# A query, key and value stage rewritten between an expert layer and a scan: unrolled, other block order, smaller rings

### Which function is being tuned?

```python
x = x + 0.5 * ffn(layernorm(x))            # ffn1
# attention: b = 8, l = 512, d = 256, H = 2 heads of 128
x_n = layernorm(x)
qkv = silu(x_n @ W_qkv)                    # (8, 512, 768)
q, k = q / (norm(q) + 1e-5), k / (norm(k) + 1e-5)
lr = softplus(x_n @ W_lr + b_lr + BASE_LR_INV)   # 6 rates a row
w0n, w1n, w2n = norms of the columns of w0, w1, w2
for chunk in 8 chunks of 64 rows:          # the scan
    gate, hb = k @ w0, k @ w2
    ...                                    # gradients, two Newton-Schulz steps
    w0, w1, w2 = renormalized(w + step)
    o = silu(q @ w0) * (q @ w2) @ w1
x = x + rmsnorm(o) @ W_proj
x = x + 0.5 * ffn(layernorm(x))            # ffn2
```

### What does the change do?

The loop over block pairs is unrolled. The blocks are taken in the order 4, 0, 2, 6, 1, 3, 5, 7. Block 4 is normalized in ffn1's last dense block, and its normalized rows stay on the chip. Rows and cols are buffered in rings of 6 and 4 tiles, and each tile is stored by itself. Exp and Ln run once for all 32 tiles, in the last block; the rates stay on the chip, and the scan reads each tile's from there by a transfer of its own. The lengths of the fast weights are taken in blocks 3 to 5 and their root in the last. The scan's first chunk of each unit is loaded during qkv. The weights are loaded first, with a semaphore apart from the bias; the wait for the pick table is put at its first use.

```diff
+QKV_ORDER = (4, 0, 2, 6, 1, 3, 5, 7)
+    R_ROWS, R_COLS = 6, 4
+        rows = sb("rows", [P, R_ROWS, QKV])
+        cols = sb("cols", [P, R_COLS, QKV])
...
 # ffn1, GpSimd: after fetch(RT - 2)
+            def root_of_handed():
+                pool.wait_ge(var_ready, NB + NS_ + 1)
+                nc.gpsimd.tensor_tensor(rstd[:, :], var_eps[:, :], t.minus_half[:, 0:TPB], ALU.pow)\
+                    .then_inc(rstd_ready, 1)
...
 # ffn1, VectorE: bn_stats, bn_aggr, + EPS in moments_of_handed, then
+            def normalize_handed():
+                dve.wait_ge(rstd_ready, NB + NS_ + 1)
+                for tt in range(TPB):
+                    own.done(V.tensor_scalar(xn[:, tt, :], x_in[:, HANDED % 2, tt, :], mean_var[:, tt, 0:1],
+                                             rstd[:, tt:tt + 1], ALU.subtract, ALU.mult))
+                own.settle()
-                {}]
+                {4: [(moments_of_handed,)], 14: [(normalize_handed,)]} if first else {}]
...
 # qkv, the order of TensorE and ScalarE
+        def in_turn(products, transposes, prepare):
+            products(0)
+            products(1)
+            for i in range(NBLK):
+                g, more = i * TPB, i + 1 < NBLK
+                products(g + 2)
+                transposes(g)
+                products(g + 3)
+                if more:
+                    prepare(i + 1)
+                transposes(g + 1)
+                if more:
+                    products(g + 4)
+                transposes(g + 2)
+                if more:
+                    products(g + 5)
+                transposes(g + 3)
...
 # qkv, SyncE
-            def store(b, j, blocks):
-                sp.wait_ge(cols_out, blocks * TPB + (TPB + 1))
-                sp.dma_start(turned_out[b], cols[:, j, :, :]).then_inc(stored[j], 16)
-                sp.wait_ge(rates_done, blocks + 1)
-                sp.dma_start(rows_out[b], rows[:, j, :, D:]).then_inc(stored[j], 16)
+            def store(g):
+                sp.wait_ge(unit_done, g + 1)
+                sp.dma_start(rows_out[row_of(g)], rows[:, g % R_ROWS, D:]).then_inc(rows_stored[g % R_ROWS], 16)
+                sp.wait_ge(cols_out, g + 1)
+                sp.dma_start(turned_out[row_of(g)], cols[:, g % R_COLS, :]).then_inc(cols_stored[g % R_COLS], 16)
+
+            def first_chunk(g):
+                u = row_of(g) // CHUNKS
+                sp.wait_ge(rows_stored[g % R_ROWS], 16 * (g // R_ROWS + 1))
+                sp.wait_ge(cols_stored[g % R_COLS], 16 * (g // R_COLS + 1))
+                sp.dma_start(fast.cols[:, u, :], turned_out[row_of(g)]).then_inc(fast.first[u], 16)
+                sp.dma_start(fast.rows[:, u, 0:2 * D], rows_out[row_of(g)]).then_inc(fast.first[u], 16)
...
 # qkv, GpSimd
+            for g in range(TILES):
+                if g % TPB == 2 and g // TPB + 1 < NBLK:
+                    prepare(g // TPB + 1)
+                lengths(g)
+                if g == TILES - TPB:
+                    pool.wait_ge(fast_norm2, 3)
+                    nc.gpsimd.tensor_tensor(fast.w_norm[:, :], norm2_of_fast[:, :], t.half[:, 0:3 * HEADS],
+                                            ALU.pow).then_inc(fast_norm, 1)
...
 # qkv, ScalarE: in transposes(g)
+                if g == TILES - 3:
+                    act.wait_ge(rate_args, 1)
+                    nc.scalar.activation(rate_abs[:, :, :], rate_abs[:, :, :], ACT.Exp, scale=-1.0)\
+                        .then_inc(rate_exped, 1)
+                if g == TILES - 2:
+                    act.wait_ge(rate_exped, 1)
+                    nc.scalar.activation(rate_abs[:, :, :], rate_abs[:, :, :], ACT.Ln, bias=1.0)\
+                        .then_inc(rate_lns, 1)
...
 # qkv, VectorE
+            def fast_lengths(k):
+                if k == 0:
+                    dve.wait_ge(fast.loaded[0], 16 * 4)
+                own.link(V.tensor_tensor(w_square[:, :, :], fast.wT[:, 0, k], fast.wT[:, 0, k], ALU.mult))
+                ins = V.tensor_reduce(norm2_of_fast[:, k * HEADS:(k + 1) * HEADS], w_square[:, :, :], AX.X, ALU.add)
...
+                if 3 <= i < 6:
+                    fast_lengths(i - 3)
+            rates()
...
 # scan, SyncE
-                sp.dma_start(rows[:, p, :], rows_in[row]).then_inc(loaded[p], 16)
+                sp.dma_start(rows[:, p, 0:2 * D], rows_in[row]).then_inc(loaded[p], 16)
+                sp.dma_start(rows[:, p, 2 * D:], fast.rates[:, bass.ds(row * RATES, RATES)]).then_inc(loaded[p], 16)
...
             for p in range(UNITS):
-                load_kv(p, p * CHUNKS)
-            for p in range(UNITS):
-                load_q(p, p * CHUNKS)
+                sp.sem_inc(loaded[p], 48)
+                sp.sem_inc(q_loaded[p], 16)
```

More of the change, by code:

```diff
@@ L54 @@
 NS = (3.4375, -4.78125, 2.03125)
[L55 removed]
+SCAN_VECTOR_STEPS = 52
 class Steps:
@@ L89, in __init__ @@
         self.j, self.blocks, self.tiles, self.uses = j, blocks, tiles, uses
[L92 to L120, removed]
 def constants(nc, t, sem, gate_dram):
@@ L143, in _ @@
                                         base=0, pattern=[[-1, P]], channel_multiplier=1)
[L146 to L157, removed]
 class Prep:
@@ L614, in _ @@
                 fetch(k)
+                if first and k == RT - 2:
+                    root_of_handed()
                 if k == 0:
@@ L851, in spread @@
                     pe.wait_ge(combT_ready, b.blocks + 1)
+                    if b.blocks == 0:
+                        pe.wait_ge(pick_in, 16)
                 if f % SPAN == 0:
@@ L1025, in normalize, with moments_of_handed @@
                 ins.then_inc(xn_ready, 1)
+            def moments_of_handed():
+                mine = x_in[:, HANDED % 2, :, :]
+                dve.wait_ge(y_ready, HANDED + 2)
+                for tt in range(TPB):
+                    own.done(V.bn_stats(stats[:, tt, :], mine[:, tt, :]))
+                own.settle()
+                own.done(V.memset(pad[:, :], 0.0))
+                for tt in range(TPB):
+                    own.done(V.bn_aggr(mean_var[:, tt, :], stats[:, tt, :]))
+                own.settle()
+                V.tensor_scalar(var_eps[:, :], mean_var[:, :, 1], EPS, None, ALU.add).then_inc(var_ready, 1)
+            def normalize_handed():
+                dve.wait_ge(rstd_ready, NB + NS_ + 1)
+                for tt in range(TPB):
+                    own.done(V.tensor_scalar(xn[:, tt, :], x_in[:, HANDED % 2, tt, :], mean_var[:, tt, 0:1],
+                                             rstd[:, tt:tt + 1], ALU.subtract, ALU.mult))
+                own.settle()
             def bcast(ap, n):
@@ L1362, in qkv @@
         qk_turn, v_turn = pb("qk_turn"), pb("v_turn")
-        w_in = sem("w_in")
+        w_in, bias_in = sem("w_in"), sem("bias_in")
         x_loaded = [sem(f"x_loaded{j}") for j in range(2)]
-        stored = [sem(f"stored{j}") for j in range(2)]
+        rows_stored = [sem(f"rows_stored{r}") for r in range(R_ROWS)]
+        cols_stored = [sem(f"cols_stored{r}") for r in range(R_COLS)]
         var_ready = sem("var_ready")
@@ L1388, in qkv, with row_of @@
         block = ctx.enter_context(nc.Block())
[L1391 to L1415, removed]
+        def row_of(g):
+            return QKV_ORDER[g // TPB] * TPB + g % TPB
@@ L1429, in _, with load @@
-            load(0, 0)
+            def load(i):
+                sp.dma_start(x_in[:, i % 2, :, :], x1[QKV_ORDER[i]].rearrange("p (t d) -> p t d", t=TPB))\
+                    .then_inc(x_loaded[i % 2], 16)
+            def store(g):
[3 more added lines that the diff above has]
+                sp.dma_start(turned_out[row_of(g)], cols[:, g % R_COLS, :]).then_inc(cols_stored[g % R_COLS], 16)
@@ L1432, in _ @@
-            load(1, 1)
+            load(1)
+            sp.dma_start(bias[:, :], b_lr.to_broadcast([P, RATES])).then_inc(bias_in, 16)
+            load(2)
             for p in range(UNITS):
@@ L1436, in _ @@
                     sp.dma_start(fast.w[:, p, :, 2 * bb:2 * bb + 2, :], fast_w).then_inc(fast.loaded[p], 16)
[L1437 to L1446, removed]
+            for g in range(TILES):
+                store(g)
+                i = g // TPB
+                if g % TPB == 1 and i + 3 < NBLK:
+                    sp.wait_ge(xn_ready, i + 2)
+                    load(i + 3)
+                if g % TPB == 3 and 4 <= i < 6:
+                    for n in range(2):
+                        first_chunk((i - 4) * 2 * TPB + n * TPB)
@@ L1448, in _, with prepare @@
+            for r in range(R_ROWS):
+                sp.wait_ge(rows_stored[r], 16 * len(range(r, TILES, R_ROWS)))
+            for r in range(R_COLS):
+                sp.wait_ge(cols_stored[r], 16 * len(range(r, TILES, R_COLS)))
         @block.gpsimd
         def _(pool):
-            def prepare(b):
-                pool.wait_ge(var_ready, b.blocks + 1)
+            def prepare(i):
+                pool.wait_ge(var_ready, i)
                 nc.gpsimd.tensor_tensor(rstd[:, :], var_eps[:, :], t.minus_half[:, 0:TPB], ALU.pow)\
```

(236 more changed lines are left out.)

33 lines of the change are left out of this document (18 added, 15 removed).

### Where does the old version spend its time?

One profiled execution on the slowest core, in us unless ns is written; L12 is line 12 of the kernel. 1 busy time (PEld: TensorE's weight loads), 2 busy tenths in 40 slices (PEclk: granted clock), 3 DMA queues, 4 the chain that ended last, 5 costly groups with the idle time before them and its releaser, 6 DMA issues. The chain is left out here.

```text
span 2277.1 us, 45061 instructions
## 1 busy us (share of the span) xinstructions
PE 2013.2 (88%) x15568; PEld 1334.1 (59%) x15568; DVE 1643.9 (72%) x3717; ACT 1182.1 (52%) x2232; POOL 792.1 (35%) x645
## 2 busy tenths in 40 slices
PE   6989998889997885798998998856999999889998
PEld 3646565555564553577777777644565665555655
DVE  6786676667883774788888888846677666666885
ACT  3443235553322774788888888832342334554322
POOL 3435750006650442222222332212132762003761
PEclk9999999999998997899999999978999999999999
DMA  5551117982214345111111111033110105994220
GB/s 176 199 185 58 59 43 175 214 197 60 62 48 146 141 164 183 34 43 42 44 44 51 42 42 33 13 112 145 40 45 33 57 31 108 213 216 114 59 61 25
DMA packets 249554, 213.82 MB, mean 94 GB/s; under 512 B 154252, under 2 KB 213204, under 8 KB 249392
## 3 DMA queue, kind: packets, MB, share of 16 engines
q1 hardware_dynamic: 226352, 173.82, 27.2%
q0 software_dynamic: 18432, 21.07, 3.2%
q10 hardware_dynamic: 4608, 16.78, 1.8%
HBM read 93.99 MB, written 113.34 MB: 91 GB/s over the span
## 5 line engine op out<-in xcount | busy, mean ns | idle before, releaser
L829 PE MATMUL ffn_gu<-ffn_x_hi,w_cut 128*128 128x512 bf16 x1920 | 616.9, 383 | 5.5 <-ACT ffn_sg L651 3.1
L651 ACT ACTIVATE ffn_sg<-ffn_gu 128x512 f32<-128x512 f32 x240 | 143.0, 596 | 543.0 <-PE ffn_gu L829 542.9
L1872 ACT ACTIVATE scan_arena<-scan_ps 128x512 bf16<-128x512 f32 (+4 forms) x640 | 329.3, 579 | 77.6 <-PE scan_ps L1942 49.9
L829 PE MATMUL ffn_gu<-ffn_x_lo,w_cut 128*128 128x512 bf16 x960 | 368.2, 384 | 0.0
L567 POOL DMA_INDIRECT ffn_arena<-ys,ffn_r_idx x192 | 206.3, 1075 | 456.3 <-DMA ys<-ffn_slot_temps 365.4
L867 PE MATMUL ffn_out<-w_cut,ffn_h_hi 128*128 128x256 bf16 x1920 | 329.0, 274 | 17.3 <-DVE ffn_h_lo L1174 16.7
L1159 DVE TENSOR_TENSOR ffn_su<-ffn_sg,ffn_gu 128x512 f32<-128x512 f32 x240 | 164.7, 686 | 216.4 <-PE ffn_gu L829 208.2
L829 PEld LDWEIGHTS ffn_gu<-ffn_x_hi,w_cut 128*128 128x128 bf16 x1920 | 190.8, 99 | 213.2 <-issue 13.2
L867 PE MATMUL ffn_out<-w_cut,ffn_h_lo 128*128 128x256 bf16 x960 | 262.6, 274 | 0.0
L1942 PE MATMUL scan_ps<-scan_arena 128*128 128x128 bf16 x2688 | 238.8, 220 | 13.5 <-ACT scan_arena L1872 9.5
L559 POOL DMA_INDIRECT xs<-ffn_arena,ffn_r_idx x192 | 197.8, 1030 | 129.7 <-issue 85.3
(11 more groups left out here) (260 smaller groups left out, 3825.8 us busy)
## 6 DMA issues: line engine op xcount, KB each, us to landing
ys<-ffn_slot_temps SPq DMA_DIRECT2D x128, 256.0 KB, 3.1
xs<-ffn_arena ACTq DMA_DIRECT2D x32, 512.0 KB, 2.7
cols<-qkv_cols SPq DMA_DIRECT2D x8, 1536.0 KB, 5.4
ffn_slot_temps<-ffn_w_dram SPq DMA_DIRECT2D x12, 768.0 KB, 4.5
rows<-qkv_rows SPq DMA_DIRECT2D x8, 1036.0 KB, 8.5
scan_rows<-rows SPq DMA_DIRECT2D x32, 259.0 KB, 2.8
scan_cols<-cols SPq DMA_DIRECT2D x32, 256.0 KB, 2.6
ffn_slot_temps<-down_s_dram SPq DMA_DIRECT2D x16, 384.0 KB, 3.4
```

The lines of the kernel that those rows point to most:

```text
L651: nc.scalar.activation(sg[:, f % 2, :], g_ps[f % 2][:, :], ACT.Silu)\
L829: ins = nc.tensor.matmul(out[:, :], w(v, f, a, kk), xp[:, b.j, kk, :], start=(kk == 0 and n == 0), stop=(kk == KK - 1 and n == 2))
L1872: return nc.scalar.activation(out, in_, ACT.Copy, scale=scale)
```

### How fast was the old version?

| what | us |
| --- | --- |
| median of 3 runs (lowest, highest) | 2280.74 (2279.87, 2281.36) |
| the profiled execution's own time | 2278.9 |
| its span in the trace | 2277.1 |
| first load of qkv issued | 715.36 |
| first matmul of the scan | 895.89 |
| squared lengths of the fast weights and their root (VectorE, GpSimd) | 881.25 to 887.89 |
| one table load of ScalarE (four a block in qkv) | 1.28 |

### Did it help?

The edit saved 1.1% of the run time.

The changed kernel takes 2256.18 us (four runs, 2255.82 to 2256.58) against 2280.79 us: 24.6 us less, a ratio of 0.9894 with a 95% interval of 0.9882 to 0.9905. The profiled execution took 2256.58 us, its span is 2254.7 us; against the 2277.1 us of before the spans differ by 22.4 us. The other 2.2 us are that the profiled execution of before, at 2278.9 us, lay 1.9 us under its median, and that of after 0.4 us above.

A forecast was written before the change was run, and what follows sets the result against it. The kernel was taken as bound stage by stage, with the change acting on the query, key and value stage; entry 6, middle 6 and exit 9 sum to 21 us, so 2259.7 us; predicted 2259.5 us, range 2249 to 2268.

The forecast's parts named there:

- Entry: Border from ffn1 to the query, key and value stage: 10.6 us from load to first product, about 6 us saved.
- The 4.5 us taken for the weights' load: Stage entry: only the weights' load stays ahead of the products, taken as 4.5 us from the 4.0 us store-to-load time.
- Exit: End of the stage, ahead of the scan: TensorE idles 13.88 us; one small store and a copy remain, about 9 us saved.
- Middle: Stage loop, a GpSimd and VectorE chain: 17.2 us a block against 18.3 to 19.5, about 12 us over eight blocks.
- the sum of the table loads: Stage loop: the gain was expected to be about 12 us over eight blocks, not all ScalarE table loads added up.
- The price of the fast weights' lengths: Stage loop: squared lengths and their root, 6.6 us, move from the end into the chain and count against the gain.
- the net of the middle: Stage loop: about 12 us gained less 6.6 us for the fast weights' lengths and root, net about 6 us.
- the moved wait for the pick table: TensorE's wait for the pick table, put at its first use: claimed to do nothing.
- the moved wait for the bias: Wait for the stage's bias, moved apart from the weights: claimed to do nothing.
- The way to the other side: Scan: 28 extra rate loads hold each chunk 1 us, straight-line code costs the middle its gain, 2294 us; slower given 0.02.

### Why was the prediction right in its sum, and wrong in two terms?

The kernel became 24.6 us faster (2280.79 to 2256.18); 21 were forecast. The main cause is that TensorE no longer stands idle at three borders between phases: 6.4 us less at the entry of the stage, 9.15 us less at its exit, 3.4 us less at the start of the second expert layer, 19 of the 22.4 us by which the two profiled spans differ. The rewritten middle gave 3.8 us.

- Entry, about 6 us forecast from moving load, moments and normalization of the first block into the expert layer: right. From last store to first product it takes 8.27 us instead of 14.66; with that work put back into the stage, 14.55. The 4.5 us taken for the weights' load were borrowed from the 4.0 us between a store and the next load; the weights landed 4.2 us after their issue, against 5.3 before, so this size came out by luck. That VectorE has room for it there is borne out: the layer's last store stood at 711.3 and 712.1 us in two traces with neither the handed work nor the rest of the new stage, at 713.2 in one with the new stage but without the handed work, and at 711.9 to 712.7 in those with it.
- Exit, about 9 us forecast from a small last store and a load that is gone: right, 9.15 us. With the last four tiles stored together 5.6 us came back, with the first chunks loaded by the scan 3.1.
- Middle, 12 us forecast from blocks of 17.2 us: right as far as it goes. An undisturbed block takes 17.1 us, and with the fast weights' lengths moved to the end the middle took 144.8 us against 156.9 before, 12.1 less. The prediction took the blocks of before, 18.3 to 19.5 us, as they were and didn't ask why they differ. They differ by the clock: one step (from one tile's root on GpSimd to the next) took 5.00 to 5.12 us instead of 3.81 in three blocks, and the 5 us from the turn of a block on TensorE had a mean granted clock of 0.66 in these three and of 1.00 in the other four; that is 3.7 of the 12.1 us. The forecast that the gain would not be the sum of the table loads held too: with four loads of 1.28 us put back in each of seven blocks, 36 us of loading, the kernel took 13.2 us more, and the middle 14.8. That is more than the 12.1 us, so no run shows that the unrolled loop, the order of the blocks or the rings make the middle shorter by themselves; none separates them.
- The price of the fast weights' lengths, moved from the end of the stage into its blocks, was a term that was mis-sized: 6.6 us were taken, the time that they and their root took at the end before (881.25 to 887.89); they cost 8.3 us in the middle. The three blocks with a length are 6.9 us longer together, although the lengths are busy for only 4.2 of it, and their root costs 1.4 in the last block. Each length delays the turn of the next block; twice TensorE then works at a lower clock (0.66 in the 5 us from the turn on), and a later step loses another 1.3 us. So the net of the middle was 3.8 us, not 6. Put at the end, the lengths cost 1.8 us at the exit, and the kernel takes 2249.88 us. Before, they did not lengthen the exit: the root ended at 887.89 us, and the scan's first load, behind the last stores, was issued at 892.21.
- That the moved wait for the pick table (TensorE's wait for a table that is read later) would do nothing was the step that failed. It holds for the first expert layer, where TensorE's first turn waits for the normalization until 11.65 us anyway. In the second the first block is normalized already, and TensorE's first turn waited for the table until 3.97 us after the phase's first load. Moved alone, the wait was worth 3.6 us (2277.45 us against 2281.06).
- That the moved wait for the bias would do nothing does not fit the trace either. VectorE has the bias ready at 724.4 us and first adds it at 727.48, so VectorE loses nothing by it. But before, TensorE waited for weights and bias on one semaphore ahead of its first product. Both had landed then (721.1 and 722.6 us, the product at 726.00). In the changed kernel the first product starts at 720.93 and the bias lands at 724.2: had TensorE still waited for it, the product would have started some 3 us later (an estimate from these times; no run puts the shared wait back). So about half of the entry's 6.4 us needed that wait moved.
- The way to the other side, 28 extra loads of rates that hold the scan back, did not come about: from its first matmul to the next phase's first load the scan took 621.68 us against 622.43.

The two mis-sized terms went against each other (2.2 us lost in the middle, 3.4 gained in the second layer), so the sum came closer than its parts by luck.

### What carries over to other kernels?

Follow the idle time of the engine that sets the end across each border of phases, and ask of each wait there who reads what it waits for; waits put at their readers, a first block prepared a phase earlier, small last stores and first loads taken early gave 19 us here. A semaphore that two loads share, as the weights and the bias did, makes the reader of one wait for both. Check a wait in every phase that runs the same code, since what hides it in one may be missing in the next. Work that is moved off the end is only a gain if it made the end longer where it stood, and if it doesn't go into the chain that sets the loop's time.

### What did the runs show of the hardware that was not expected?

The length of TensorE's wait ahead of a block's turn did not settle whether its clock fell. In the changed kernel the turn takes 1.09 us after a wait of 2.27 us, and 1.78 after 3.71:

```profile
789.51 1.09 PE L1503 MATMUL qkv_x_turn<-ident,xn 128*128 128x128 f32 x8 [2.27 <-DVE xn L1553]
...
808.09 1.78 PE L1503 MATMUL qkv_x_turn<-ident,xn 128*128 128x128 f32 x8 [3.71 <-DVE xn L1553]
```

The same kernel by windows (busy time of each engine, then the granted clock, share of DMA and GB/s):

```profile
core 0: us, PE busy (x) PEld busy (x) DVE busy (x) ACT busy (x) POOL busy (x), PEclk, DMA share, GB/s
791.00:808.00 17.00, 13.12 (x53) 7.66 (x51) 13.97 (x35) 7.06 (x17) 8.60 (x9) 1.00 0.53 186
808.00:813.00 5.00, 4.91 (x18) 3.77 (x19) 3.17 (x7) 2.07 (x4) 2.65 (x3) 0.66 0.02 7
813.00:828.00 15.00, 11.11 (x47) 6.77 (x46) 11.59 (x31) 5.89 (x14) 6.82 (x7) 1.00 0.88 287
```

The 5 us after the longer wait have a mean granted clock of 0.66, so a part of them went at the lower level of 1.2 GHz, and the stretches around them at 2.4 GHz. With ScalarE's table loads put back into every block the same wait of 2.27 us is followed by a slow turn:

```profile
775.96 1.80 PE L1511 MATMUL qkv_x_turn<-ident,xn 128*128 128x128 f32 x8 [2.27 <-DVE xn L1561]
```

The 5 us from this turn on have 0.66 too. In the kernel before, seven waits of 2.09 to 2.29 us were followed by a mean clock of 0.66 three times and of 1.00 four times. All ten waits of 3.71 us, in five traces, were followed by 0.50 to 0.66. A wait of 3.58 us ahead of the last block was followed by a turn of 1.09 us in the changed kernel, and by one of 1.97 us with the first block's load and normalization put back into the stage, and with the last four tiles stored together. In these two traces this is the 2.2 us by which the middle is longer though its code was not edited. With the first chunks loaded by the scan two earlier steps are long instead, 5.54 and 5.30 us in place of 4.09. What decides it stays open.
